# Normalising the t rows on two engines, turning them at one bank, and subtracting the next x later

### Which function is being tuned?

```python
x = x + _layernorm(mixer(_layernorm(x)))       # this sum is t
x = x + _layernorm(ffn(_layernorm(x)))

# mixer, M = 4, top 2
g, v, d = (einsum('bsd,mde->mbse', x, W) + b for W, b in ((Wg, bg), (Wv, bv), (Wd, bd)))
x_scan = sigmoid(g) * tanh(v)
a = 0.001 + 0.998 * sigmoid(d)
h = linear_scan(x_scan, a)                     # h_t = a_t * h_{t-1} + x_t, along the 1024 tokens
mixer = einsum('bsm,mbsd->bsd', comb, h)       # comb: softmax over the two best of four gates

# ffn, E = 8, one expert for each batch
z = layernorm(x) * ln_g + ln_b
probs = softmax(batchnorm(mean(z, tokens)) @ Wr + br)
idx, gate = argmax(probs), max(probs)
y = relu(z @ W_down[idx] + b_down[idx]) @ W_up[idx] + b_up[idx]
ffn = y * gate
```

### Which lines change?

VectorE now normalises token tiles 0 to 3 of t, right after `scale_t`. ScalarE normalises tiles 4 to 7 in one go ahead of reading bank 20, in place of two tiles ahead of each of banks 20 to 23. TensorE turns both halves ahead of product 23 instead of one at 23 and one at 25, and routes at 26 instead of 28. ScalarE's reads of the turned rows (`high_u`) come at 22 and 23 instead of 24 and 25, `shares` at 25 instead of 26. On VectorE, `split_x`, the subtraction that gives the low half of the next x, moves from before the third scan to after `route_index`; `route_in` moves ahead of `low_u`, and `route_share` behind the fourth scan. The transfer that transposes the low half of x comes after the one that loads the expert.

```diff
--- before.py
+++ after.py
@@ -169,7 +169,6 @@
         decay_ready = sem("decay_ready")
         input_ready = sem("input_ready")
         scanned = sem("scanned")
-        u_late = sem("u_late")
         h_turned = sem("h_turned")
         mix_started = sem("mix_started")
         combined = sem("combined")
@@ -187,8 +186,8 @@
 
         a_link, a_root_in, a_root = sem("a_link"), sem("a_root_in"), sem("a_root")
         resid_loaded, t_ready, t_link = sem("resid_loaded"), sem("t_ready"), sem("t_link")
-        t_root_in, t_root, t_scaled, u_ready, u_turned = (
-            sem("t_root_in"), sem("t_root"), sem("t_scaled"), sem("u_ready"), sem("u_turned"))
+        t_root_in, t_root, t_scaled, u_turned = sem("t_root_in"), sem("t_root"), sem("t_scaled"), sem("u_turned")
+        u_by_scalar, u_by_vector = sem("u_by_scalar"), sem("u_by_vector")
         x_factor, t_factor = sem("x_factor"), sem("t_factor")
 
         uh_ready, ul_ready = sem("uh_ready"), sem("ul_ready")
@@ -365,15 +364,14 @@
                 sp.dma_start(resid[:, b.par], x_t[bass.ds(b.n, 1)].rearrange("a p t d -> p (a t) d")
                              ).then_inc(resid_loaded, 16)
 
-            def turn_x(b):
-
-                for half, split in ((0, xh_split), (1, xl_split)):
-                    sp.wait_ge(split, b.n)
-                    if half == 0:
-                        sp.wait_ge(main_filled, EVAC * b.n - EVAC + 1)
-                    sp.sem_inc(turn_begun, 1)
-                    sp.dma_start_transpose(x_feat[:, b.par, half].rearrange("p t k j -> p (t k) j"),
-                                           x_tok[:, half].rearrange("p t d -> p (t d)")).then_inc(x_fed, 16)
+            def turn_x(b, half):
+
+                sp.wait_ge(xl_split if half else xh_split, b.n)
+                if half == 0:
+                    sp.wait_ge(main_filled, EVAC * b.n - EVAC + 1)
+                sp.sem_inc(turn_begun, 1)
+                sp.dma_start_transpose(x_feat[:, b.par, half].rearrange("p t k j -> p (t k) j"),
+                                       x_tok[:, half].rearrange("p t d -> p (t d)")).then_inc(x_fed, 16)
 
             def prefetch_x(b):
 
@@ -388,8 +386,10 @@
 
             def run(j, r, full=True):
                 b, back = Batch(2 * j + r, r % 2, False), Batch(2 * j + r - 1, 1 - r % 2, False)
-                turn_x(Batch(2 * j + r + 1, 1 - r % 2, False))
+                nx = Batch(2 * j + r + 1, 1 - r % 2, False)
+                turn_x(nx, 0)
                 load_expert(back)
+                turn_x(nx, 1)
                 if full:
                     prefetch_x(Batch(2 * j + r + 2, r % 2, False))
                 store(back)
@@ -407,7 +407,8 @@
                 sp.wait_ge(out_stored, 16 * (B - 1 + 2 * C))
 
             load_x(Batch(1, 1, False))
-            turn_x(Batch(1, 1, False))
+            turn_x(Batch(1, 1, False), 0)
+            turn_x(Batch(1, 1, False), 1)
             prefetch_x(Batch(2, 0, False))
             sp.wait_ge(experts_ready, 6)
             load_resid(Batch(0, 0, False))
@@ -592,12 +593,11 @@
 
             def normalise(key, rows, scaled, ready, b, ts):
 
+                act.wait_ge(scaled, done(b, ts[0] // (T // C)) if b.cut else done(b))
                 for t in ts:
-                    act.wait_ge(scaled, done(b, t // (T // C)) if b.cut else done(b))
                     ins = act.activation(normed[:, t], rows[:, t], ACT.Identity, bias=shift[key][:, t:t + 1],
                                          scale=mul_by[key][:, t:t + 1])
-                    if t % (T // C) == T // C - 1:
-                        ins.then_inc(ready, 1)
+                ins.then_inc(ready, 1)
 
             def normalise_x(nx, ts):
                 for t in ts:
@@ -608,7 +608,7 @@
                     ins.then_inc(xh_split, 1)
 
             def normalise_t(pv, ts):
-                normalise("t", t_rows(pv), t_scaled, u_ready, pv, ts)
+                normalise("t", t_rows(pv), t_scaled, u_by_scalar, pv, ts)
 
             def start_mix(bt, pv, ts):
 
@@ -639,11 +639,11 @@
                 NORM_X, MIX = (7, 29) if pv else (29, 25)
                 for i, bank in enumerate(banks(bt)):
                     if pv:
-                        if 20 <= i < 24:
-                            normalise_t(pv, pair(i, 20))
-                        if i in (24, 25):
-                            high_u(pv, i - 24)
-                        if i == 26:
+                        if i == 20:
+                            normalise_t(pv, tiles(1))
+                        if i in (22, 23):
+                            high_u(pv, i - 22)
+                        if i == 25:
                             shares(bt)
                         if i == 28:
                             router_sigmoids(pv)
@@ -1094,15 +1094,16 @@
                 t_moments(pv)
                 scan(bt, pcs[1])
                 scale_t(pv)
-                split_x(nx)
+                normalise("t", t_rows(pv), t_scaled, u_by_vector, pv, 0)
                 scan(bt, pcs[2])
                 rank_mixers(bt)
+                route_in(pv)
                 low_u(pv)
                 weights_of(bt)
-                route_in(pv)
                 route_index(pv)
+                split_x(nx)
+                scan(bt, pcs[3])
                 route_share(pv)
-                scan(bt, pcs[3])
                 scan(bt, pcs[4])
                 for c in range(C):
                     join_h(pv, c)
@@ -1155,7 +1157,7 @@
                     t_moments(bt, c)
                 for c in range(C):
                     scale_t(bt, c)
-                normalise("t", t_rows(bt), t_scaled, u_late, bt, 1)
+                normalise("t", t_rows(bt), t_scaled, u_by_vector, bt, 1)
                 low_u(bt, 0)
                 route_in(bt)
                 route_index(bt)
@@ -1238,10 +1240,7 @@
                 ins.then_inc(h_turned, 1)
 
             def turn_u(pv, c=None):
-                if pv.cut and c == C - 1:
-                    pe.wait_ge(u_late, 1)
-                else:
-                    pe.wait_ge(u_ready, done(pv, c))
+                pe.wait_ge(u_by_scalar if (c == 0) == pv.cut else u_by_vector, pv.n + 1)
                 turn_rows(u_turned, c)
 
             def route(pv):
@@ -1329,12 +1328,13 @@
                             gates(nx)
                     else:
                         finish_h(bt, pv, i)
-                        if i in (23, 25):
-                            c = (i - 23) // 2
-                            pe.wait_ge(combined, summed_up(pv, 3, c))
-                            turn_u(pv, c)
+                        if i == 23:
+                            for c in range(C):
+                                pe.wait_ge(combined, summed_up(pv, 3, c))
+                                turn_u(pv, c)
+                        if i == 26:
+                            route(pv)
                         if i == 28:
-                            route(pv)
                             for c in range(C):
                                 low_u_done(pv, c)
                                 turn_h(bt, 0, c)
```

### Where does the old version spend its time?

The page is one execution under the profiler, slowest core; times in us unless marked ns, Lnnn a source line. Parts: engine busy times, 40 slices in busy tenths (PEclk is TensorE's granted clock), DMA queues, the critical chain, the costliest instruction groups (busy, mean ns, idle before and its releaser), DMA issues. The chain is left out here.

```text
span 692.5 us, 11013 instructions
## 1 busy us (share of the span) xinstructions
PE 627.7 (91%) x3457; PEld 330.4 (48%) x3457; DVE 588.4 (85%) x1261; ACT 445.7 (64%) x785; POOL 163.2 (24%) x238
## 2 busy tenths in 40 slices
PE   3999989999999999999999999999999999999132
PEld 1455444455545554455545554455545554454121
DVE  7593999879998799879998799979998789779976
ACT  2747747875678657875678657875678655876033
POOL 2006034102720074102720074102720051101111
PEclk9989999999999999999999999999999999999755
DMA  8700531120313023120313023120311010000003
GB/s 226 203 1 0 122 110 44 32 73 1 123 31 103 1 77 80 32 73 1 122 31 103 1 73 84 32 73 1 122 31 43 1 56 8 0 12 2 0 20 113
DMA packets 63711, 39.14 MB, mean 57 GB/s; under 512 B 34935, under 2 KB 63643, under 8 KB 63643
## 3 DMA queue, kind: packets, MB, share of 16 engines
q1 hardware_dynamic: 63644, 38.34, 20.1%
HBM read 21.03 MB, written 8.39 MB: 42 GB/s over the span
## 5 line engine op out<-in xcount | busy, mean ns | idle before, releaser
L1227 PE MATMUL ps_main<-x_feat,w_hi 128*128 128x512 f16 x1536 | 472.0, 381 | 2.4 <-ACT x_feat L540 1.5
L1227 PE MATMUL ps_main<-x_feat,w_lo 128*128 128x512 f16 x768 | 292.6, 381 | 0.0
L1227 PEld LDWEIGHTS ps_main<-x_feat,w_hi 128*128 128x128 f16 x1536 | 151.1, 98 | 180.8 <-issue 3.3
L837 DVE TENSOR_TENSOR_SCAN hid<-decay_s,value_s 128x1024 f32<-128x1024 f32 (+1 forms) x64 | 144.8, 2263 | 6.7 <-DVE value_s L857 1.7
L561 ACT ACTIVATE value_s<-ps_main,vecs 128x512 f32<-128x512 f32 x128 | 88.8, 694 | 85.6 <-PE ps_main L1227 85.6
L561 ACT ACTIVATE decay_s<-ps_main,vecs 128x512 f32<-128x512 f32 x128 | 88.6, 692 | 64.2 <-PE ps_main L1227 51.1
L1227 PEld LDWEIGHTS ps_main<-x_feat,w_lo 128*128 128x128 f16 x768 | 75.4, 98 | 83.6 <-issue 1.4
L561 ACT ACTIVATE gate_s<-ps_main,vecs 128x512 f32<-128x512 f32 x128 | 89.0, 695 | 39.9 <-PE ps_main L1227 32.7
L446 POOL TENSOR_TENSOR root_y<-root_in_y,neg_half 128x8 f32<-128x8 f32 (+1 forms) x9 | 18.8, 2091 | 303.5 <-DVE root_in_y L943 303.5
L850 DVE SCALAR_TENSOR_TENSOR mixed<-ps_aux,comb,mixed 128x256 f32<-128x256 f32 x192 | 77.2, 474 | 12.0 <-PE ps_aux L1237 9.6
L857 DVE TENSOR_TENSOR value_s<-gate_s,value_s 128x1024 f32<-128x1024 f32 (+1 forms) x66 | 78.5, 1189 | 6.5 <-ACT value_s L561 6.5
(11 more groups left out here) (157 smaller groups left out, 555.4 us busy)
## 6 DMA issues: line engine op xcount, KB each, us to landing
x_in<-in_L_attn_x SPq DMA_DIRECT2D x16, 512.0 KB, 4.2
resid<-in_L_attn_x SPq DMA_DIRECT2D x7, 1024.0 KB, 5.2
out<-resid SPq DMA_DIRECT2D x7, 1024.0 KB, 4.5
expert<-experts SPq DMA_DIRECT2D x8, 192.5 KB, 2.2
w_stage<-in_L_attn_Wg SPq DMA_DIRECT2D x4, 256.0 KB, 4.3
w_stage<-in_L_attn_Wd SPq DMA_DIRECT2D x4, 256.0 KB, 5.5
w_stage<-in_L_attn_Wv SPq DMA_DIRECT2D x4, 256.0 KB, 5.6
u_split<-in_L_ffn_W_down SPq DMA_DIRECT2D x4, 256.0 KB
```

The lines of the kernel that those rows point to most:

```text
L837: dve.tensor_tensor_scan(states(pc), staged(decay_s, pc, pc.c), staged(value_s, pc, pc.c), start, ALU.mult, ALU.add).then_inc(scanned, 1)
L1227: ins = pe.matmul(ps_main[:, i % BANKS], w[:, 3 * m + kind, k, half * P:(half + 1) * P], feat(low, bt, k, c), start=(n == 0), stop=(n == 3 ...
```

### How long did it take before?

| | before |
| --- | --- |
| time, median of 3 | 693.75 us (693.16 to 694.43) |
| the profiled execution | 694.38 us, span 692.5 us |
| PE (TensorE matmul) busy | 627.7 us, 91% |
| DVE (VectorE) busy | 588.4 us, 85% |
| ACT (ScalarE) busy | 445.7 us, 64% |
| POOL (GpSimd) busy | 163.2 us, 24% |
| mean TensorE clock granted | 0.968 of full |

### What did the forecast say?

The prediction took TensorE, 91% busy, to bound the loop. Its sum was 693.75 - 7.1 (stall at the turn) + 0.7 (routing) = 687.3 us; it said 687.0 us, range 685.0 to 691.0.

### What happened to the run time?

| | before | after |
| --- | --- | --- |
| time, median of 4 each, same chip | 693.89 us | 683.90 us (683.65 to 684.27) |
| the profiled execution | 694.38 us, span 692.5 us | 683.75 us, span 681.9 us |
| mean TensorE clock granted | 0.968 | 0.966 |
| PE busy | 627.7 us, 91% | 624.9 us, 92% |
| DVE busy | 588.4 us, 85% | 595.3 us, 87% |

A forecast was written before the change was run, and what follows sets the result against it.

The forecast's parts named there:

- The stall at the turn: TensorE's seven waits inside the loop for ScalarE's normalised t rows, about 1.0 us each, go entirely: 7.1 us saved.
- TensorE's own work: On TensorE at the turns of the t rows: work unchanged, since the second turn is only moved.
- read bank 20: ScalarE's read of bank 20 comes about 1.6 us later, but still before product 23 needs it.
- the step that failed: Routing is asked for earlier; its wait, 0.3 us in a usual batch, may grow by 0.1 us, 0.7 us in all.
- VectorE's slack: VectorE's 2.52 us idle before joining h absorbs about 1.4 us more work per batch and the moved subtraction of x.
- The fourth multiply: On VectorE, behind the moved subtraction: fourth multiply and scan come at nearly the old time, 296.5 us.
- The danger that the prediction named: VectorE's added 1.4 us and late fourth scan delay ScalarE's reads and three banks: near 696 us; slower by over 0.2%, chance 0.07.

### Why was the prediction wrong?

The main cause of the 10.0 us is that two engines normalise the t rows. TensorE no longer waits for them inside the loop, and ScalarE has 2 us less to do per batch just where its queue was holding up the routing. With ScalarE normalising all eight tiles and everything else as changed, the kernel took 693.4 us, as long as before (693.7 us beside it), while with VectorE's half it took 684.2 us. The gain has a second condition: VectorE's subtraction for the next x had to make room, and with it put back alone the kernel took 696.4 us. (In the runs named here, the transfers that transpose x are plain copies, which moved neither the kernel before nor the changed one by more than 0.3 us.)

**The stall at the turn: right in kind, too small.** The prediction took seven waits of 1.0 us, 7.1 us in all, from the view of waits, and said that they go entirely. They went, and TensorE got back 8.4 us. The view counts idle time from the end of the last matmul, and those ends are modelled: a product matmul is listed with 0.38 us although the next one starts 0.216 us later. Each wait is thus shown 0.16 us too short, which over seven is 1.1 of the 1.3 us. The Trainium skill, "Perfetto Trace Analysis", section "Summary: the profiler window per engine type", says that TensorE's reported window ends at an estimated end; the 0.38 us against a spacing of 0.216 us agree with it. Joining the two turns makes TensorE's own work no shorter: two turns of 8 transposes cost 0.87 us each when nothing is waited for, one of 16 costs 1.75 us. The prediction also had ScalarE read bank 20 some 1.6 us later; counted from the start of its normalising the read comes 1.0 us later (1.98 us after it instead of 0.98), and nothing waits for it.

**Routing: the step that failed.** The prediction put the wait at routing at 0.3 us in a usual batch and said that, asked for earlier, it may cost 0.7 us more in all. It cost 4.1 us less. This 4.8 us is more than the whole miss: the sum came to 687.3 us and 683.9 us was measured, and new waits took part of the difference back. The prediction moved the request and the input as if both depended on VectorE's list of work. But in the kernel before VectorE was itself waiting at this place for ScalarE's reads of the turned rows. The view of waits has the line:

```profile
DVE u_split L890 <- ACT u_split L574: 9.6, 16, 2.6
```

In the changed kernel the wait on the same line is 1.6 us in 2 times. ScalarE had gone without a gap from bank 19 to those reads, with 4.3 us of normalising in between, and half of that is now on VectorE. Two runs bear on this. With routing alone put back to its old place and order, the kernel took 684.3 us and routing had no wait: the new order is worth nothing in time. With the two turns apart again in addition, it took 686.1 us, and 3.1 of the 4.1 us at routing were still gained; the turns' place was worth 0.8 us there. That ScalarE's shorter queue is what gave these 3.1 us is read from the traces: the last of those reads ends 1.7 us earlier, measured from when TensorE could first have turned. The late subtraction alone is no likely cause of them, since it was VectorE that waited there, but no run tried it alone, and none took work off ScalarE without also giving it to VectorE. With ScalarE normalising all eight tiles, routing had no wait either, because TensorE then stood at the turn instead, 1.6 us per batch. By the sum of starts over seven batches, turn and routing together (with the turn of the states that follows routing) cost 38.0 us before, 36.9 us in that run and 25.5 us in the changed kernel. So the second engine removes the two stalls taken together; how they divide depends on where TensorE first asks.

**VectorE's slack: right, but the margin was small.** The prediction said that the longer work and the late subtraction are absorbed ahead of joining h. The idle time there went from 2.52 to 1.12 us. The fourth multiply, said to come at nearly the old time, came 1.2 us earlier, counted from the start of `shift_t`, the last step of the factors for t (13.05 us after it instead of 14.22), and its own waits for ScalarE's reads were gone by then. The move of the subtraction was needed: with it back ahead of the third scan, TensorE waited about 2 us for the routing input in six batches and the kernel took 696.4 us. The danger that the prediction named, VectorE late enough to make the kernel slower, is real, but it showed at the routing input and not at ScalarE's reads, and it took these 2.3 us ahead of that input.

**New waits: not foreseen.** The other turns of the states (h, between the products) cost 2.5 us more. Some 1.7 us of this stand in two of the seven batches, those that follow a turn of the loop, where TensorE now waits for VectorE's mixing sums: 2.9 instead of 1.75 us for one turn, less a little that is gained at the turn ahead of it. In the trace of after, VectorE has an idle 0.88 and 0.91 us at those two turns of the loop, with nothing that the profile shows as its cause:

```profile
248.48 2.71 DVE L753 BATCH_NORM_STATS2 stats_x<-x_in 128x6 f32<-128x256 f32 x8 [0.88 <-issue]
```

```profile
256.49 1.09 PE L1239 MATMUL ps_aux<-ident,hid 128*128 128x128 f32 x8 [0.27 <-DVE mixed L850]
257.98 1.09 PE L1239 MATMUL ps_aux<-ident,hid 128*128 128x128 f32 x8 [0.40 <-DVE mixed L850]
```

In the trace of before the same instruction follows with no gap. Such a gap, of 0.8 us or more, stands in all five traces in which VectorE normalises t rows inside the loop, also in the one with the subtraction put back in its old place, and in none of the three in which it does not. So it comes with VectorE's half of the normalising; by what mechanism stays open. The other 0.8 us is the clock: near 100 us TensorE stood 2.71 us, before and after alike, but only in the trace of after did the granted clock then fall (0.53 from 104 to 107 us, against 1.00), so that eight transposes were listed with 1.97 us instead of 1.09 and products followed at 0.43 instead of 0.216 us, the lower of the clock's two levels. In the trace with routing put back it did not fall either, so these 0.8 us are not a fixed cost of the change.

The sum with measured terms is 693.9 - 8.4 - 4.1 + 2.5 = 683.9 us.

### What carries over to other kernels?

When a piece of work is moved off an engine, look at everything that stands behind it in that engine's order, and not only at the wait that the move is meant for: here the second wait was worth half as much as the first. Before pricing a wait from one engine's list of work, ask whether that engine was itself waiting there, and for whom. Work put on an engine with slack still needs a place whose next reader can wait: the same 2.3 us per batch caused no wait that was found behind the expert's index, and 12 us in all ahead of the third scan.

### What did the runs show of the hardware that was not expected?

The spacing of product matmuls (128 by 512, f16, each with its own weight load) is 0.216 us at the full clock, while each is listed with 0.38 us, so stalls of TensorE come out 0.16 us short in the view of waits and shorter ones do not show at all. The two routing matmuls start 0.13 us apart when TensorE has waited for their input and 0.03 us apart when it has not, so a wait cost 0.10 us more than its own length. A wait of 2.71 us of TensorE, the same in both traces, was followed by a granted clock of 0.53 over 3 us in one and of 1.00 in the other. Scaling and shifting four tiles of 128 by 256 f32 takes VectorE 1.38 us and ScalarE 2.06 us.
